# Decoder layer on one core: the choice of tokens for two chunks moved into cross-attention's drain, and the last norm split in three chains

## The chip, the cores and the metric

The kernel runs on one core of one Trainium2 chip. A core has TensorE (matrix multiplies and transposes, written to PSUM), VectorE, ScalarE, GpSimd, and SyncE, which issues the transfers. The metric is the device time of one execution in microseconds, the median of several. In the profile the engines are PE (PEld is its loading of weights), DVE, ACT, POOL and SP.

## The reference

x is (4, 1024, 256) and ctx (4, 64, 256), with 16 heads. Three sub-layers follow each other, each with a residual sum and a layer norm:

```python
x = layernorm(x + self_attention(x))
x = layernorm(x + cross_attention(x, ctx, ctx))
x = layernorm(x + ffn(x))

def ffn(x):                        # 32 experts x 4 sets = 128 columns (e, s)
    grouped = x.reshape(b, s // 32, 32, d)
    logits = einsum('bntd,des->bntes', grouped, Wc) + bc + tie     # tie: 0 to 1e-6 over the 32 tokens
    perm = (logits == max(logits, over the 32 tokens of the group))
    permuted = einsum('bntd,bntes->bnesd', grouped, perm)          # each column gets one token per group
    inner = relu(einsum('bnesd,esdf->bnesf', permuted, W1) + b1)
    result = einsum('bnesf,esdf->bnesd', inner, W2) + b2
    return einsum('bnesd,bntes->bntd', result, perm)
```

## The kernel before, in words

The 4096 rows of x lie in `x_all` as 32 tiles of 128 rows by 256, worked on in 8 chunks (`CHUNKS`) of 4 tiles (`CHUNK`), so a chunk has CW = 512 rows. The kernel is a row of phases. Each is a block in which every engine has its own hand-written list of instructions, in order, and semaphores between the lists; a block's end is a point that all engines reach before the next block starts. Since each list is in order, an instruction that waits holds everything behind it on its engine.

**`cross_attention_phase`** (its lists begin at `@block.sync`) works its chunks in a software pipeline. In iteration c of TensorE's list it makes the scores of chunk c (`scores`, four tiles, into the two score banks `SS[0]` and `SS[1]`, L1140), turns the normalised probabilities of chunks c and c - 1 (`turn_probs`, L1148, into the work banks `W[0]` and `W[1]`), and for chunk c - 1 makes the values (`values`, L1175) and the output projection (`output`, L1125). ScalarE makes the exponentials and copies PSUM out (`values_out`, L1257), and scales the rows with the norm's factors (`second_norm`, L1268). VectorE makes maxima, sums, the residual (`second_residual`, L1347), the statistics (L987) and the norm's factors (`norm`, L995 to L1002, a chain of small dependent instructions). GpSimd normalises the probabilities (L1420). Iteration 8 (`c == CHUNKS`) is the drain: there are no more scores, and what is left of chunk 7 goes through. SP loads W1 and then the four small router arrays at the end of its list.

**`route_phase`** chooses and gathers. For each chunk TensorE turns its rows (`turn_x`, L1526, into `T[0]` and `T[1]`), ScalarE copies them to `xT` (`rows_out`, L1616), TensorE makes the logits (`logits`, L1534, into `L`), VectorE chooses (`choose`: sum with bias and tie L1662, maximum L1667, comparison L1670, the result in `perm_all`), TensorE turns the choice (`turn_perm`, L1543), ScalarE copies it (`perm_rows`, L1627). ScalarE and VectorE split the rows into two half-precision parts (`high_part` L1621, `low_part` L1677). The gather (`gather`, L1558, two halves per chunk) multiplies both; its results are copied by ScalarE and VectorE (`taken`, L1607). After each four chunks comes the hidden layer (`hidden_layer`, L1578; L1689, L1637). TensorE's list begins:

```python
            turn_x(0)
            logits(0)
            turn_x(1)
            logits(1)
            pe.wait_ge(ident_ready, 1)
            turn_perm(0)
            turn_x(2)
            for c in range(CHUNKS):      # gather(c,0), turn_perm(c+1), logits(c+2), gather(c,1), turn_x(c+3)
```

**`combine_phase`** makes the second matrix (`outer`, L1811, L1817, copied at L1861) for one half of the columns at a time, turns the results (`turn`, L1825, copied at L1866), combines them by the choice (`combine`, L1835), and VectorE adds them to the rows (L1903) and takes statistics (L987), four tiles at a time. The last norm has its 32 tiles in `NORMS`, three ranges: tiles 0 to 15 and 16 to 27, whose factors GpSimd makes in two chains (`pool_norm_factors`, L1716 to L1731), and 28 to 31, whose factors VectorE makes. ScalarE scales tiles 0 to 27 (L1871), VectorE 28 to 31 (L1927). SP stores each chunk when its tiles are scaled (L1798).

Of the kernel before, what the change touches and what calls it, by code (L numbers as in the profile page):

```python
# [13 lines left out]
P = 128  # L14
# [966 lines left out]
NORM_LINKS = 4 + 11  # L981
# [23 lines left out]
def cross_attention_phase(nc, io, attn_scratch, x_all, w1, ident, router, early):  # L1005

    with ExitStack() as ctx:
# [28 lines left out]

        W = [psum(f"W{n}", [P, 2 * 512]) for n in range(2)]
# [44 lines left out]

        block = ctx.enter_context(nc.Block())

        @block.sync
        def _(sp):
# [26 lines left out]
        @block.tensor  # L1113
        def _(pe):
# [67 lines left out]

            for c in range(CHUNKS + 1):
# [3 lines left out]
                if before:  # L1187
# [3 lines left out]
                    turn_probs(c - 1, 3)  # L1191
                if now:
                    scores(c, 1)
# [116 lines left out]
        def _(dve):  # L1310
# [63 lines left out]

            for c in range(CHUNKS + 1):
                now, ahead, before = c < CHUNKS, c + 2 < CHUNKS, c >= 1
# [11 lines left out]
                if ahead:  # L1388
# [5 lines left out]
                if ahead:  # L1394
# [6 lines left out]
                norm(last, 0 if ahead else 1, 1 if before else 0)  # L1401
# [65 lines left out]
def route_phase(nc, io, x_all, w1, ident, router, perm_all, inner, w2, spare_words):  # L1467

    with ExitStack() as ctx:
# [12 lines left out]
        xT = spare_words[:, 0:2 * CW].rearrange("p (c t) -> p c t", c=2)  # L1482
        lg = spare_words[:, 2 * CW:3 * CW]
        gmax = sb("gmax", [P, CHUNK_GROUPS])
        perm = spare_words[:, 3 * CW:4 * CW].bitcast(F16).rearrange("p (n t e) -> p n t e", n=2, t=CHUNK)
# [32 lines left out]
        def _(pe):  # L1518
            def turn_x(c):
                wait(pe, xT_ready, c)  # L1520
# [9 lines left out]
            def logits(c):  # L1530
                pe.wait_ge(xT_ready, c + 1)
                wait(pe, perm_ready, c)
# [4 lines left out]
            def turn_perm(c):  # L1537
                pe.wait_ge(perm_ready, c + 1)
                pe.wait_ge(xT_ready, min(c + 2, CHUNKS))
# [24 lines left out]
            def hidden_layer(n):  # L1564
# [6 lines left out]
                elif piece == 1:  # L1571
                    pe.wait_ge(xT_ready, min((span + 1) * SPAN + 3, CHUNKS))
# [9 lines left out]

            turn_x(0)
            logits(0)
            turn_x(1)
            logits(1)
# [24 lines left out]
        def _(act):  # L1611
            def rows_out(c):
                act.wait_ge(turned, c + 1)
                wait(act, logits_done, c)
# [24 lines left out]
            rows_out(0)  # L1639
            high_part(0)  # L1640
            rows_out(1)
# [17 lines left out]
        def _(dve):  # L1659
            def choose(c):  # L1660
                dve.wait_ge(logits_done, c + 1)
# [4 lines left out]
                dve.wait_ge(lg_step, c * 2 + 1)  # L1666
                nc.vector.tensor_reduce(gmax[:], lg.rearrange("p (g t) -> p g t", t=GT), AX.X, ALU.max) \  # L1667
                    .then_inc(lg_step, 1)
                dve.wait_ge(lg_step, c * 2 + 2)
# [26 lines left out]
            choose(0)  # L1696
            low_part(0)
            choose(1)
# [35 lines left out]
def combine_phase(nc, x_all, w1, ident, perm_all, inner, w2, b2p, ones, out):  # L1734

    with ExitStack() as ctx:
# [10 lines left out]
        NORMS = ((0, TILES // 2), (TILES // 2, TILES - CHUNK), (TILES - CHUNK, TILES))  # L1747
# [121 lines left out]
        def _(act):  # L1869
            def scaled(t):  # L1870
                ins = nc.scalar.activation(x_all[:, t, :], x_all[:, t, :], ACT.Identity, scale=ln_r[:, t:t + 1],  # L1871
                                           bias=ln_m[:, t:t + 1])
                if t % CHUNK == CHUNK - 1:
# [153 lines left out]
```

## Time and profile before

| | us |
|---|---|
| median of three runs | 979.22 |
| lowest, highest | 977.39, 980.1 |
| the profiled execution | 987.94 |
| its span, first to last instruction | 986.1 |
| PE, ACT, DVE, POOL busy in it | 857.2, 746.7, 530.5, 242.9 |

TensorE's mean granted clock is 0.952 of full speed. The page also shows the span in 40 slices, each some 24.7 us, as tenths of busy time:

```profile
PE   5669999999999999998999988999998476569992
ACT  2349999989999889999999975788888545425457
PEclk9789999999999999999999997999999879869996
DMA  3235323211221132135400003111500040000004
```

A digit of 9 is 90% and more, a digit in PEclk is the granted clock. Cross-attention ends and the route phase starts in slice 32, near 788 us; the combine phase runs from 886 us.

### The profile page before, as it was taken

Reading aid. Unit: us, or ns where it says so; the run is one execution under the profiler, and the core shown is the slowest. Engines: PE = TensorE matmul, PEld = TensorE weight load, DVE = VectorE, ACT = ScalarE, POOL = GpSimd, SP = SyncE. Lnnn points to the kernel's source line nnn. Section 1 sums busy time; section 2 is a strip of 40 time slices with the busy share of each in tenths; the row PEclk is TensorE's granted clock in tenths of the full one; section 3 lists DMA queues with packets and bytes.
Section 4 is the critical chain, followed back from the end, with each engine's and each line's share of the span. In section 5 each row is a group of like instructions: output and inputs, shape, how many; then the busy total and the mean of one; then the engine's idle time right before and its main releaser. Section 6 shows DMA issues by size and latency. Waiting matters only on the chain. (4 is left out here: it accounts for less than half of the span.)

```text
span 986.1 us, 19366 instructions
## 1 busy us (share of the span) xinstructions
PE 857.2 (87%) x7708; PEld 404.8 (41%) x7708; DVE 530.5 (54%) x1116; ACT 746.7 (76%) x1125; POOL 242.9 (25%) x168
## 2 busy tenths in 40 slices
PE   5669999999999999998999988999998476569992
PEld 2422323332333223222333325666665344457771
DVE  7964435434443444441242326888888556526663
ACT  2349999989999889999999975788888545425457
POOL 4423202220222022137100005444553200000012
PEclk9789999999999999999999997999999879869996
DMA  3235323211221132135400003111500040000004
GB/s 126 77 102 162 81 57 86 75 29 49 76 72 32 50 76 61 32 103 147 128 7 12 7 17 107 44 44 44 199 1 1 0 172 2 3 3 3 2 2 171
DMA packets 92311, 60.70 MB, mean 62 GB/s; under 512 B 41008, under 2 KB 87984, under 8 KB 91824
## 3 DMA queue, kind: packets, MB, share of 16 engines
q1 hardware_dynamic: 92208, 59.28, 20.2%
q8 instruction: 70, 1.15, 0.5%
q14 instruction: 33, 0.27, 0.1%
HBM read 42.48 MB, written 16.78 MB: 60 GB/s over the span
## 5 line engine op out<-in xcount | busy, mean ns | idle before, releaser
L604 ACT ACTIVATE prob<-S 128x1024 f32<-128x1024 f32 x512 | 480.2, 1027 | 47.6 <-PE S L397 47.6
L411 PE MATMUL O<-prob,vall 128*32 128x512 f32 x2048 | 247.8, 602 | 0.0
L397 PE MATMUL S<-qst,kst 64*128 64x512 f16 x1024 | 167.8, 384 | 15.7 <-ACT prob L604 10.3
L397 PEld LDWEIGHTS S<-qst,kst 64*128 64x128 f16 x1024 | 35.2, 94 | 190.0 <-ACT prob L604 172.7
L411 PEld LDWEIGHTS O<-prob,vall 128*32 128x32 f32 x2048 | 53.7, 109 | 117.0 <-issue 111.2
L924 POOL TENSOR_TENSOR early<-early 128x1024 f32<-128x1024 f32 x11 | 21.9, 1988 | 272.3 <-DVE early L717 272.3
L1420 POOL TENSOR_TENSOR pn<-pr,rden 128x1024 f32<-128x1024 f32 x32 | 60.8, 1903 | 38.0 <-DVE rden L1344 38.0
L330 PE MATMUL X<-wqkv,early 128*128 128x256 f32 (+1 forms) x176 | 65.5, 505 | 2.7 <-DVE parts L686 2.7
L1413 POOL TENSOR_TENSOR x_all<-early 128x1024 f32<-128x1024 f32 x8 | 18.9, 2364 | 161.3 <-POOLq L76 117.5
L717 DVE COPY early<-X 128x512 f32<-128x512 f32 x22 | 15.2, 692 | 77.5 <-PE X L330 77.5
L731 DVE COPY oT<-O 128x512 f32<-128x512 f32 x32 | 22.0, 689 | 54.8 <-PE O L411 54.8
L737 DVE RECIPROCAL rden<-X 128x16 f32<-128x16 f32 x32 | 8.2, 257 | 78.1 <-PE X L418 78.1
L1320 DVE TENSOR_REDUCE mx<-SS 128x16 f32<-128x1024 f32 x32 | 38.9, 1216 | 12.6 <-PE SS L1140 12.6
L1866 ACT COPY w<-E 128x512 f32<-128x512 f32 x44 | 24.9, 587 | 24.2 <-PE E L1825 24.2
L931 POOL TENSOR_TENSOR ra<-ra,rb 128x1024 f32<-128x1024 f32 x16 | 37.6, 2351 | 22.2 <-DVE ra L663 21.9
L330 PEld LDWEIGHTS X<-wqkv,early 128*128 128x128 f32 x176 | 30.7, 189 | 28.9 <-issue 27.2
L1140 PE MATMUL SS<-early 64*128 64x256 f32 x256 | 38.7, 425 | 3.5 <-PEq L76 3.2
L1148 PE MATMUL W<-ident,pn 128*128 128x128 f32 x256 | 32.8, 276 | 7.7 <-DVE y L1347 4.0
L1241 ACT COPY pT<-W 128x1024 f32<-128x1024 f32 x32 | 31.6, 1014 | 10.1 <-PE W L1148 10.1
L1231 ACT ACTIVATE pr<-SS,less_mx 128x64 f32<-128x64 f32 x128 | 38.0, 353 | 0.8 <-DVE less_mx L1327 0.8
L330 PE MATMUL S<-wqkv,early 128*128 128x512 f32 (+1 forms) x80 | 32.6, 568 | 6.8 <-DMA wqkv<-in_w_qkv 6.3
L1825 PE MATMUL E<-ident,res 128*128 128x128 f32 x256 | 35.4, 284 | 3.1 <-ACT res L1861 3.1
(202 smaller groups left out, 1364.6 us busy)
## 6 DMA issues: line engine op xcount, KB each, us to landing
qk_parts<-parts SPq DMA_DIRECT2D x64, 128.0 KB, 2.0
kst<-qk_parts SPq DMA_DIRECT2D x128, 64.0 KB, 2.4
qst<-qk_parts SPq DMA_DIRECT2D x128, 64.0 KB, 2.4
attn_scratch<-attn SPq DMA_DIRECT2D x32, 128.0 KB, 2.1
w<-in_W SPq DMA_DIRECT2D x1, 4096.0 KB, 12.4
w<-in_W2T SPq DMA_DIRECT2D x1, 4096.0 KB, 13.1
out<-x_all SPq DMA_DIRECT2D x8, 512.0 KB, 2.8
at<-attn_scratch SPq DMA_DIRECT2D x24, 128.0 KB, 2.7
```

The lines of the kernel that those rows point to most:

```text
L330: return pe.matmul(bank, x_tile(p, u, ci), wqkv[:, ci, cols], start=(ci == 0), stop=(ci == 1))
L397: mm = pe.matmul(S[tile % 3][:, parity * QW:(parity + 1) * QW], kst[rows, b % 2, pair, kt * P:(kt + 1) * P], qst[rows, b % 2, pair, qh * Q ...
L411: mm = pe.matmul(O[h * VW:(h + 1) * VW, :], vall[:, (b * KT + kt) % VSLOTS, g * HG + h, :], prob[:, n % PROBS, h, :], start=(kt == 0), sto ...
L604: nc.scalar.activation(prob[:, n % PROBS, 2 * j:2 * j + 2, :].rearrange("p h q -> p (h q)"), S[tile % 3][:], ACT.Exp, scale=1.0 / (D ** 0. ...
L931: nc.gpsimd.tensor_tensor(ra[:, p % 2], ra[:, p % 2], rb[:], ALU.add).then_inc(rotated, 1)
L1140: mm = pe.matmul(SS[t % 2][:, col:col + TILE_HEADS * KC], qT[rows, g, t * P:(t + 1) * P], kept["kbd"][rows, c // 2, g].rearrange("p h k -> ...
L1148: mm = pe.transpose(W[PROB_BANK[t]][:, h * P:(h + 1) * P], pn[:, t, h * P:(h + 1) * P], ident[:])
L1231: ins = nc.scalar.activation(pr[:, t, head], SS[t % 2][:, head], ACT.Exp, bias=less_mx[:, j:j + 1], scale=float(D) ** -0.5, accum_out=tota ...
L1241: nc.scalar.copy(pT[:, :, t * P:(t + 1) * P], W[PROB_BANK[t]][:].rearrange("p (h q) -> p h q", q=P)) \
L1320: nc.vector.tensor_reduce(mx[:, t % 2, :], SS[t % 2][:].rearrange("p (h k) -> p h k", k=KC), AX.X, ALU.max).then_inc(max_ready, 1)
L1420: nc.gpsimd.tensor_tensor(pn[:, t, :].rearrange("p (h k) -> p h k", k=KC), pr[:, t, :].rearrange("p (h k) -> p h k", k=KC), rden[:, t, :, ...
L1825: mm = pe.transpose(turn_banks[k % 4][:, g * HALF_C:(g + 1) * HALF_C], res[:, 4 * k + g, :], ident[:])
```

## The change

First, the choice for chunks 0 and 1 (`CHOSEN = 2`) is taken out of the route phase and made in cross-attention. TensorE turns their rows into `SS[0]` and makes their logits in `SS[1]`. VectorE, not ScalarE, copies the turned rows. `xT`, `lg` and the places in `perm_all` lie in words of `early` whose contents are used up by then. The counts that the route phase waits for are lowered by two. Second, in the combine phase GpSimd's second chain covers tiles 16 to 23, VectorE's chain tiles 24 to 31; ScalarE scales up to tile 26 (`BY_ACT` = 27), VectorE tiles 27 to 31, so chunk 6 is made by both and SP waits for both.

```diff
+CHOSEN = 2
+def route_views(early):
+    return {"xT": early[:, 6144:7168].rearrange("p (c t) -> p c t", c=2), "lg": early[:, 7168:7680],
+            "perm_all": early[:, 0:2048].bitcast(F16)}
...
 # cross_attention_phase, SP
+            for dst, src in ((router["wc"], io["Wc"]), (router["b1"], io["b1"]), (router["bc"], io["bc"]),
+                             (router["tie"], io["tie"].to_broadcast([P, GT]))):
+                sp.dma_start(dst, src).then_inc(router_loaded, 16)
             sp.dma_start(w1[:].rearrange("p (c n) -> p c n", c=2), io["W1"].rearrange("p c e f -> p c (e f)")) \
                 .then_inc(w1_loaded, 16)
-            for dst, src in ((router["wc"], io["Wc"]), (router["b1"], io["b1"]), (router["bc"], io["bc"]),
-                             (router["tie"], io["tie"].to_broadcast([P, GT]))):
-                sp.dma_start(dst, src).then_inc(w1_loaded, 16)
-            sp.wait_ge(w1_loaded, 16 * 5)
+            sp.wait_ge(w1_loaded, 16)
...
 # TensorE
+            def turn_x(k):
+                pe.wait_ge(x2_ready, k + 1)
+                if k == 0:
+                    pe.wait_ge(z_ready, p_count(LAST, 2))
+                else:
+                    pe.wait_ge(rows_copied, k)
+                for ci in range(2):
+                    for t in range(CHUNK):
+                        mm = pe.transpose(SS[0][:, ci * CW + t * P:ci * CW + (t + 1) * P],
+                                          x_all[:, k * CHUNK + t, ci * P:(ci + 1) * P], ident[:])
+                mm.then_inc(rows_turned, 1)
+            def logits(k):
+                pe.wait_ge(rows_copied, k + 1)
+                if k == 0:
+                    pe.wait_ge(exp_done, p_count(LAST, BY_HEADS))
+                    pe.wait_ge(router_loaded, 16 * 4)
+                else:
+                    pe.wait_ge(chosen, k)
+                for ci in range(2):
+                    mm = pe.matmul(SS[1][:, 0:CW], router["wc"][:, ci, :], ahead["xT"][:, ci, :], start=(ci == 0),
+                                   stop=(ci == 1))
+                mm.then_inc(logits_made, 1)
...
                     turn_probs(c - 1, 3)
+                if c == CHUNKS:
+                    logits(0)
...
                     values(c - 1)
...
+                if c == CHUNKS:
+                    turn_x(1)
                 if before:
                     bank_free(pe, 0, 3, c)
                     output(c - 1)
+                if c == LAST:
+                    turn_x(0)
+                elif c == CHUNKS:
+                    logits(1)
...
 # VectorE
+            def rows_out(k):
+                dve.wait_ge(rows_turned, k + 1)
...
+                nc.vector.tensor_copy(ahead["xT"].rearrange("p c t -> p (c t)"), SS[0][:]).then_inc(rows_copied, 1)
+            def choose(k):
+                dve.wait_ge(logits_made, k + 1)
...
+                if c == CHUNKS:
+                    choose(0)
+                    rows_out(1)
                 if before:
                     second_residual(c - 1)
...
                     last = statistics(1, y2, taken["O"], c)
+                if c == LAST:
+                    rows_out(0)
                 dve.wait_ge(normalised, min(c + 1, CHUNKS) * CHUNK)
...
+            choose(1)
...
 # route_phase
-            turn_x(0)
-            logits(0)
-            turn_x(1)
-            logits(1)
             pe.wait_ge(ident_ready, 1)
...
-            rows_out(0)
             high_part(0)
-            rows_out(1)
             perm_rows(0)
...
-            choose(0)
             low_part(0)
-            choose(1)
             low_part(1)
...
 # combine_phase
-        NORMS = ((0, TILES // 2), (TILES // 2, TILES - CHUNK), (TILES - CHUNK, TILES))
+        NORMS = ((0, TILES // 2), (TILES // 2, TILES - 2 * CHUNK), (TILES - 2 * CHUNK, TILES))
+        BY_ACT = TILES - CHUNK - 1
...
-                if k < CHUNKS - 1:
-                    sp.wait_ge(normed, k + 1)
-                else:
-                    sp.wait_ge(normed_dve, 1)
+                sp.wait_ge(normed, min(k, CHUNKS - 2) + 1)
+                if k >= CHUNKS - 2:
+                    sp.wait_ge(normed_dve, k - CHUNKS + 3)
...
-            for t in range(8, TILES - CHUNK):
+            for t in range(8, BY_ACT):
                 if t == NORMS[1][0]:
                     act.wait_ge(factors_pool, 2)
+                elif t == NORMS[2][0]:
+                    act.wait_ge(factors, 1)
                 scaled(t)
...
-            for t in range(*NORMS[2]):
+            for t in range(BY_ACT, TILES):
```

## Rows read from the trace of the kernel before

**Rows 1.** The page: its head, and a row of the DMA issues.
```profile
span 986.1 us, 19366 instructions
...
out<-x_all SPq DMA_DIRECT2D x8, 512.0 KB, 2.8
```

**Rows 2.** Timeline, TensorE, 740 to 800: start, duration, instruction, [idle before <-releaser].
```profile
767.42 1.97 PE L1148 MATMUL W<-ident,pn 128*128 128x128 f32 x16 [3.97 <-DVE y L1347]
...
773.07 1.92 PE L1175 MATMUL W<-pT,early 128*32 128x512 f32 x16 [1.19 <-ACT pT L1241]
776.21 3.69 PE L1125 MATMUL W<-early,oT 128*128 128x256 f32 x16 [1.22 <-ACT oT L1257]
788.35 1.94 PE L1526 MATMUL T<-ident,x_all 128*128 128x128 f32 x8 [8.45 <-PEq L1007]
791.46 3.78 PE L1534 MATMUL L<-early,wc 128*128 128x512 f32 x4 [1.16 <-ACT early L1616]
```

**Rows 3.** Timeline, VectorE, 740 to 800 us.
```profile
770.70 0.17 DVE L995 TENSOR_TENSOR mv<-stats 128x4 f32<-128x4 f32 x1 [0.76 <-POOL pn L1420]
...
779.94 1.23 DVE L1347 TENSOR_TENSOR y<-W,x_all 128x1024 f32<-128x1024 f32 x1 [6.01 <-PE W L1125]
...
795.28 0.75 DVE L1662 SCALAR_TENSOR_TENSOR early<-L,router_rows 128x512 f32<-128x512 f32 x1 [6.70 <-PE L L1534]
...
796.78 0.69 DVE L1670 TENSOR_TENSOR early<-early,gmax 128x512 f16<-128x512 f32 x1
```

**Rows 4.** Timeline, ScalarE, 740 to 800 us.
```profile
785.98 2.07 ACT L1268 ACTIVATE x_all<-y,ln_m,ln_r 128x256 f32<-128x256 f32 x4 [7.94 <-DVE ln_m L1002]
790.33 1.07 ACT L1616 COPY early<-T 128x512 f32<-128x512 f32 x2 [2.28 <-PE T L1526]
791.29 1.07 ACT L1621 ACTIVATE xp<-x_all 128x1024 f16<-128x1024 f32 x1
```

**Rows 5.** Timeline, TensorE, 800 to 850 us.
```profile
800.77 1.06 PE L1526 MATMUL T<-ident,x_all 128*128 128x128 f32 x8 [0.77 <-ACT early L1627]
801.76 0.62 PE L1558 MATMUL G<-early,xp 32*128 32x128 f16 x32
...
803.31 1.94 PE L1534 MATMUL L<-early,wc 128*128 128x512 f32 x4
...
808.83 0.63 PE L1558 MATMUL G<-early,xp 32*128 32x128 f16 x32 [2.00 <-DVE taken_x L1607]
...
816.72 1.04 PE L1558 MATMUL G<-early,xp 32*128 32x128 f16 x32 [1.94 <-DVE taken_x L1607]
...
824.59 0.63 PE L1558 MATMUL G<-early,xp 32*128 32x128 f16 x32 [2.00 <-DVE taken_x L1607]
...
830.90 1.83 PE L1578 MATMUL HB<-taken_x,w 128*32 128x64 f32 x114 [1.94 <-DVE taken_x L1607]
```

**Rows 6.** Timeline, ScalarE, 800 to 850 us.
```profile
800.04 0.59 ACT L1627 COPY early<-T 128x512 f16<-128x512 f16 x1 [2.30 <-PE T L1543]
...
801.87 1.07 ACT L1616 COPY early<-T 128x512 f32<-128x512 f32 x2 [0.29 <-PE T L1526]
```

**Rows 7.** Timelines of the tail, 945 to 987 us: ScalarE, GpSimd, VectorE.
```profile
968.94 4.55 ACT L1871 ACTIVATE x_all<-x_all,ln_m,ln_r 128x256 f32<-128x256 f32 x9
975.71 6.00 ACT L1871 ACTIVATE x_all<-x_all,ln_m,ln_r 128x256 f32<-128x256 f32 x12 [2.22 <-POOL ln_m L1731]
...
969.05 0.23 POOL L1716 TENSOR_TENSOR mv<-stats 128x12 f32<-128x12 f32 x1 [6.92 <-DVE stats L987]
...
960.23 1.41 DVE L987 BATCH_NORM_STATS2 stats<-x_all 128x6 f32<-128x256 f32 x4
...
975.11 1.39 DVE L1927 TENSOR_SCALAR x_all<-x_all,ln_r,ln_m 128x256 f32<-128x256 f32 x4
```

**Rows 8.** Windows: busy us and instructions of each engine, granted clock, DMA share, GB/s.
```profile
core 0: us, PE busy (x) PEld busy (x) DVE busy (x) ACT busy (x) POOL busy (x), PEclk, DMA share, GB/s
782.00:783.00 1.00, 0.00 (x0) 0.00 (x0) 0.90 (x5) 0.00 (x0) 0.00 (x0) 0.76 0.00 0
```

**Rows 9.** Timeline, TensorE, 945 to 987 us.
```profile
963.78 1.97 PE L1825 MATMUL E<-ident,res 128*128 128x128 f32 x8
```

More of the change, by code:

```diff
@@ L1373, in norm @@
                              (both(ln_r), both(ln_t), both(ln_h)), both(ln_m)).then_inc(factors, 1)
+            def rows_out(k):
+                dve.wait_ge(rows_turned, k + 1)
+                if k == 0:
+                    dve.wait_ge(full["x1T"], b_count(LAST))
+                    dve.wait_ge(out_bias_added, CHUNKS)
+                else:
+                    dve.wait_ge(logits_made, k)
+                nc.vector.tensor_copy(ahead["xT"].rearrange("p c t -> p (c t)"), SS[0][:]).then_inc(rows_copied, 1)
+            def choose(k):
+                dve.wait_ge(logits_made, k + 1)
+                if k == 0:
+                    dve.wait_ge(full["S"], p_count(LAST, CHUNK - 1))
+                    dve.wait_ge(full["proj"], a_count(LAST))
+                nc.vector.scalar_tensor_tensor(
+                    out=ahead["lg"].rearrange("p (g t) -> p g t", t=GT),
+                    in0=SS[1][:, 0:CW].rearrange("p (g t) -> p g t", t=GT), scalar=router["bc"][:, 0:1],
+                    in1=router["tie"][:, None, :].to_broadcast([P, CHUNK_GROUPS, GT]), op0=ALU.add, op1=ALU.add) \
+                    .then_inc(choice_step, 1)
+                dve.wait_ge(choice_step, 2 * k + 1)
+                nc.vector.tensor_reduce(gmax[:], ahead["lg"].rearrange("p (g t) -> p g t", t=GT), AX.X, ALU.max) \
+                    .then_inc(choice_step, 1)
+                dve.wait_ge(choice_step, 2 * k + 2)
+                nc.vector.tensor_tensor(ahead["perm_all"][:, k * CW:(k + 1) * CW].rearrange("p (g t) -> p g t", t=GT),
+                                        ahead["lg"].rearrange("p (g t) -> p g t", t=GT),
+                                        gmax[:, :, None].to_broadcast([P, CHUNK_GROUPS, GT]), ALU.is_equal) \
+                    .then_inc(chosen, 1)
             for c in range(CHUNKS + 1):
-                now, ahead, before = c < CHUNKS, c + 2 < CHUNKS, c >= 1
+                now, coming, before = c < CHUNKS, c + 2 < CHUNKS, c >= 1
                 if now:
@@ L1387, in _ @@
                     sums(c, 1)
-                if ahead:
+                if coming:
                     first_residual(c + 2)
@@ L1399, in _ @@
                     last = statistics(1, y2, taken["O"], c)
+                if c == LAST:
+                    rows_out(0)
                 dve.wait_ge(normalised, min(c + 1, CHUNKS) * CHUNK)
-                norm(last, 0 if ahead else 1, 1 if before else 0)
+                norm(last, 0 if coming else 1, 1 if before else 0)
+            choose(1)
         @block.gpsimd
@@ L1464, with route_phase @@
 PIECE_QUADS = QUADS // PIECES
-def route_phase(nc, io, x_all, w1, ident, router, perm_all, inner, w2, spare_words):
+def route_phase(nc, io, x_all, w1, ident, router, perm_all, inner, w2, ahead, spare_words):
     with ExitStack() as ctx:
@@ L1519, in turn_x @@
             def turn_x(c):
-                wait(pe, xT_ready, c)
+                wait(pe, xT_ready, c - CHOSEN)
                 wait(pe, perm_out, c - 1)
@@ L1530, in logits @@
             def logits(c):
-                pe.wait_ge(xT_ready, c + 1)
-                wait(pe, perm_ready, c)
+                pe.wait_ge(xT_ready, c + 1 - CHOSEN)
+                wait(pe, perm_ready, c - CHOSEN)
                 for ci in range(2):
@@ L1612, in rows_out @@
             def rows_out(c):
-                act.wait_ge(turned, c + 1)
-                wait(act, logits_done, c)
+                act.wait_ge(turned, c + 1 - CHOSEN)
+                wait(act, logits_done, c - CHOSEN)
                 for ci in range(2):
```

33 lines of the change are left out of this document (19 added, 14 removed).

## The prediction

> **What bounds the kernel now.** I read the page first. Its span is 986.1 us [rows 1], and its slices show two places where no engine is full: around 770 to 800 us, where cross-attention runs out and the route phase starts, and after 970 us, where the last norm is made. A share of the whole span says nothing there, so I went on to the timelines of the engines in these two stretches.
>
> At the first place the timeline of TensorE shows one chunk's chain alone [rows 2]: the last probabilities are turned until 771.88 (773.07 less 1.19 of idling), the values follow at 773.07, the output projection at 776.21, and it ends at 779.90. VectorE takes the residual from 779.94 [rows 3], then statistics and factors; ScalarE scales the rows from 785.98 to 788.05 [rows 4]; the route phase's first instruction comes 0.3 us behind that, at 788.35 [rows 2]. There a second chain starts from nothing: rows of chunk 0 turned, copied, logits, choice, the same for chunk 1, and at 801.76 the first gather [rows 5]. These 13.4 us hold none of the gathers that the phase is made for. From there each chunk takes the time from its first gather to the next chunk's: 7.07, 7.89, 7.87 and 6.31 us, from the starts 801.76, 808.83, 816.72, 824.59 and 830.90 (the last is the hidden layer).
>
> At the second place ScalarE ends last [rows 7]: it scales tiles 7 to 15 until 973.49, waits 2.22 us for GpSimd's factors and scales tiles 16 to 27 until 981.71. From there to the end of the span are 4.4 us of storing. GpSimd's second chain of factors starts at 969.05 after 6.92 us of idling: it waited for the statistics of tiles 24 to 27, though those of tiles 20 to 23 ended at 961.64.
>
> **Part 1: rows, logits and choice of chunks 0 and 1 move into cross-attention's drain.** I place each moved instruction in the old timeline. The costs: eight transposes 1.94 us at half clock [rows 2] and 1.06 at full [rows 5]; one chunk's logits 3.78 [rows 2] and 1.94 [rows 5]; the three instructions of a choice run from 795.28 to 797.47, 2.19 us [rows 3]. VectorE's copy of a chunk's turned rows (128x1024 from PSUM) has no row; ScalarE makes it in two pieces now [rows 4]. I take VectorE's sum of the same size from PSUM, 1.23 us [rows 3]; bounds 1.07, ScalarE's time, and twice that.
>
> Rows of chunk 0 stand behind the output projection of chunk 6, in a hole of 3.97 us before 767.42 [rows 2]: hidden even at half clock. VectorE's copy of them starts at 769.94, in its wait of 0.76 us for GpSimd before the norm [rows 3], and ends at 771.2, so that norm comes 0.5 us late, at most 1.4. Queued behind it is only the choice below; ScalarE wants the factors after its copy of the values, more than a microsecond later. Nobody waits.
>
> Logits of chunk 0 stand on TensorE between turned probabilities and values. TensorE has been busy up to there, so I take full clock: 771.88 + 1.94, less the overlap of neighbours of some 0.1, is 773.7, and the 1.19 us in which it waited for ScalarE's copy hide the most of it. The values start some **0.55 us late**; bounds 0 and, at half clock, 2.4. Behind them in TensorE's queue are the values, the output and thereby the last norm: it is on the path.
>
> Rows of chunk 1 (1.06) stand between values and output, in the wait of 1.22 us for ScalarE [rows 2]: nothing, at most 0.7 at half clock. VectorE's first choice and second copy (2.19 + 1.23) start at 774.4 or so and end at 777.9; the last residual, queued behind, waits for the output until 780.5: 2.6 us of slack. Logits of chunk 1 run behind the output, 780.4 to 782.4, beside VectorE's norm: nothing. The last choice starts when the factors are ready, 785.9 + 0.55, and ends at 788.7; ScalarE's scaling ends at 788.6. The route phase starts at 789.0, **0.65 us late**, and the choice is the last to end.
>
> The four router loads go ahead of the 4 MB of W1 on SP's queue, whose 4 MB pass in the slices around 700 us; nothing in this phase reads W1. Their new wait on TensorE costs nothing.
>
> In the route phase, ScalarE's first high part (0.97 to its successor's start, 1.07 long [rows 4]) and its copy of the first turned choice (0.59 [rows 6]) come first; the turn of that choice and VectorE's low part (it has 2 us) fit beside them. So the rows of chunk 2 are turned from 789.0 + 0.97 + 0.59 + 0.1 = 790.65. From there the old links, with the clock at half: 1.98 until ScalarE copies (788.35 to 790.33 [rows 2, 4]), 1.07 for the copy, 0.37 until logits as from 802.94 to 803.31 [rows 5, 6] and 0.18 more for the turn at half clock, the logits L, then choice and gathered halves until the next chunk's gather as before, 808.83 - 803.31 - 1.94 = 3.58 [rows 5]. That is 7.18 + L, with L from 1.94 to 3.78. TensorE has little rest from 790.65 on and its clock should rise in that stretch, as it did from the first logits to the second; I take the middle, 2.9. The second chunk's gather comes at 790.65 + 10.1 = **800.7** (799.8 to 801.6) instead of 808.83. Gain **8.1 us**, from 7.2 to 9.0, net of the 0.65 above.
>
> The clock in it: the granted clock falls within 782 to 783 [rows 8], TensorE having had no work since 779.90, and the first turns and logits of the route phase take their half-clock times. In the new kernel TensorE rests from 782.4 to 789.2, over twice as long as these 2.9 us, so the clock is down again, and the turns and logits that used to bring it up are gone: chunk 0 pays. If it stayed up, turned rows and logits would be 0.9 us faster each and the gain about 9.9. The Trainium skill, "TensorE: Matmul & The Clock Gate", section "Why this matters for your kernels", says that a pause between bursts of matmuls puts the engine back to half rate. That speaks against this part: with it the gain is the 8.1 above, without it 9.9.
>
> **Part 2: three chains of factors.** GpSimd's second chain covers tiles 16 to 23 and needs only the statistics that ended at 961.64; its first chain ended at 962.13 (969.05 less 6.92 [rows 7]). Its 6.7 us (969.05 to 975.71) then end at 968.8, ahead of ScalarE's tile 16 at 973.49: the wait of 2.22 us goes. VectorE's chain covers eight tiles instead of four and ends at 975.1 as now; ScalarE reaches tile 24 only at 973.49 + 8 x 0.49 = 977.4, so the chain could grow by 2.3 us unseen. ScalarE's spacing is 0.49 us (6.00 less 0.6 for the last, by 11); it now has 11 tiles, 16 to 26, and ends at 973.49 + 10 x 0.49 + 0.6 = **979.0**, not 981.71. VectorE has five tiles at 0.35 each from 975.11, to 976.9. Gain **2.7 us**. Late next are the stores: the last two go out together as before, and the one ahead of them has a lead of 1.5 us instead of 2.05, where a store takes 2.8 to land [rows 1]. Some of that overlap may cost, up to 0.5: gain 2.2 to 2.7.
>
> **The sum.** 8.1 + 2.7 = 10.8 us off the profiled run's 987.94: 977.1. That run lies 8.7 above the median of the three plain ones, 979.22; the terms are waits and single instructions that don't grow with it, so I take the same 10.8 off: 968.4.
>
> **Rivals.**
> (a) The clock is kinder: chunks 1 and 2 took 7.89 and 7.87 us where chunk 3 took 6.31 [rows 5], and the gather at 816.72 took 1.04 us where others take 0.62. A shifted start may spare both: 2 x 1.57 = 3.1 less, 965.3. For it: the work of these chunks is chunk 3's. Against: it fell twice here.
> (b) The clock is less kind: chunk 0 starts at half clock, and two more chunks than before stay or fall there: 971.5. For it: 7.9 us of turns and logits ahead of the first gather are gone. Against: chunk 3 was back at 6.31 behind two slow ones.
> (c) The drain pays more: chunk 0's logits run at half clock, or wait for VectorE's copy, 2.4 instead of 0.55, and the rows of chunk 1 hold the output by 0.7: 971.0.
> (d) Part 1 doesn't do what it says: the route phase keeps its first gather because its order still waits for rows or choice of chunk 0. Only part 2 is left, 976.5. Against: behind the moved steps the first gather waits for copies of ScalarE alone.
> (e) Slower, by one mechanism: the clock in the last phase, where results are turned and combined. Eight transposes took 1.97 us at half clock [rows 9], 1.06 at full [rows 5], 0.9 more for a pair of tiles, and there are 32 pairs. Should the shifted pauses leave it at half clock there, it outweighs the 10.8 from the 12th pair on; all 32 give 997. Against it: TensorE hardly rests in that phase.
>
> **How the numbers follow.** Forecast 0.55; (a) 0.17; (b) 0.14; (c) 0.06; (d) 0.04; (e) 0.02; 0.02 for what I don't see. The predicted time is the likeliest case's, 968.4. The range takes in (a), (b) and (c) with the bounds of the terms: 964.8 to 972.6. A measurement of this kernel tells about 0.3%, 2.9 us, from no change, so faster means below 976.3: forecast and (a) to (c) all lie there with 0.92, and half of the unseen. Faster 0.93, within 0.04 (d), slower 0.03.
>
> **What would show it.** In the changed trace: turned rows of chunk 0 ahead of 767.4; the values 0.5 us behind 773.07; the route phase's first instruction near 789.0, its first gather near 792.5 and the second chunk's near 800.7; GpSimd's second chain directly behind the first, ScalarE without an idle stretch from tile 7 to tile 26, and the end near 975.3. The prediction is wrong if the values come over 2 us late, if the gathers of chunks 0 and 1 lie more than 10 us apart, or if more than three chunks of the route phase take 7.8 us.

## The result, and the profile after

The changed kernel took **975.2 us** (median of 8 runs, 970.9 to 977.8); the kernel before, beside it, 982.58 (8 runs, 977.4 to 986.5). The ratio is 0.9909, 95% interval 0.9883 to 0.9934: 8.9 us faster, 6.5 to 11.5. The first three of the 8 runs of before are the three that the prediction knew; the other five have a median of 983.57. The direction was forecast, and the gain of 10.8 lies inside the interval; the time lies 6.8 us above the forecast and 2.6 above the range. The profiled run took 975.69, its span is 973.8 where before it was 986.1.

TensorE's timeline of the changed kernel, in the stretch that answers to [rows 2, 5]:

```profile
763.23 1.04 PE L1203 MATMUL SS<-ident,x_all 128*128 128x128 f32 x8
767.36 4.44 PE L1159 MATMUL W<-ident,pn 128*128 128x128 f32 x24 [3.09 <-DVE y L1391]
772.03 1.09 PE L1159 MATMUL W<-ident,pn 128*128 128x128 f32 x8 [0.23 <-ACT pT L1285]
772.96 1.88 PE L1215 MATMUL SS<-early,wc 128*128 128x512 f32 x4
774.77 1.92 PE L1186 MATMUL W<-pT,early 128*32 128x512 f32 x16
776.63 1.09 PE L1203 MATMUL SS<-ident,x_all 128*128 128x128 f32 x8
777.92 3.69 PE L1136 MATMUL W<-early,oT 128*128 128x256 f32 x16 [0.20 <-ACT oT L1301]
...
790.37 0.61 PE L1620 MATMUL T<-ident3h,early 128*128 128x128 f16 x4 [7.04 <-DVE ident3h L1766]
791.65 1.97 PE L1603 MATMUL T<-ident,x_all 128*128 128x128 f32 x8 [0.68 <-ACT early L1700]
793.55 1.04 PE L1635 MATMUL G<-early,xp 32*128 32x128 f16 x32
794.78 0.40 PE L1620 MATMUL T<-ident3h,early 128*128 128x128 f16 x4 [0.19 <-ACT early L1689]
795.02 1.94 PE L1611 MATMUL L<-early,wc 128*128 128x512 f32 x4
...
800.53 0.63 PE L1635 MATMUL G<-early,xp 32*128 32x128 f16 x32 [2.00 <-DVE taken_x L1680]
...
801.33 3.63 PE L1611 MATMUL L<-early,wc 128*128 128x512 f32 x4
```

The rows of chunk 0 (L1203, 763.23) are hidden in the hole. The turned probabilities start at 767.36 as before, but 24 of them take 4.44 us: the clock fell within this stretch, which it had not done in the trace of before. The logits follow (L1215) and the values start at 774.77 instead of 773.07. Rows of chunk 1 fit ahead of the output, which waits 0.20 us for ScalarE. The route phase starts at 790.1 instead of 788.35, turns the rows of chunk 2 at half clock (1.97), gathers for the first time at 793.55, also at half clock (1.04), and is at full clock with the turned choice of chunk 1 (0.40) and the logits (1.94). The gathers of the second chunk start at 800.53; before, 808.83. In that second chunk the clock falls once more: its logits take 3.63 us (801.33), and the chunk 8.01 instead of 6.3.

VectorE's timeline answers to [rows 3]:

```profile
769.80 1.21 DVE L1426 COPY early<-SS 128x1024 f32<-128x1024 f32 x1
...
777.75 1.23 DVE L1426 COPY early<-SS 128x1024 f32<-128x1024 f32 x1 [0.67 <-PE SS L1203]
...
789.07 0.69 DVE L1442 TENSOR_TENSOR early<-early,first_gmax 128x512 f16<-128x512 f32 x1
```

The copy of the turned rows, which had no row before, takes 1.21 and 1.23 us. The last choice ends at 789.76, as does ScalarE's scaling. The tail, as in [rows 7], with TensorE's last matmuls ahead (then ScalarE, GpSimd, VectorE):

```profile
959.69 0.43 PE L1904 MATMUL E<-w 128*32 128x128 f32 x8 [0.51 <-ACT w L1935]
...
959.50 9.95 ACT L1940 ACTIVATE x_all<-x_all,ln_m,ln_r 128x256 f32<-128x256 f32 x20
...
952.64 0.21 POOL L1785 TENSOR_TENSOR mv<-stats 128x8 f32<-128x8 f32 x1
...
958.84 0.20 POOL L1800 TENSOR_TENSOR ln_m<-mv,ln_r 128x8 f32<-128x8 f32 x1
...
965.70 1.70 DVE L1998 TENSOR_SCALAR x_all<-x_all,ln_r,ln_m 128x256 f32<-128x256 f32 x5
```

GpSimd's second chain follows the first at once and ends at 959.04; ScalarE scales 20 tiles without a pause, to 969.45; VectorE's five end at 967.40. From TensorE's last matmul to ScalarE's end are 9.33 us (960.12 to 969.45), 12.16 before (969.55 to 981.71), where TensorE's last row is

```profile
969.12 0.43 PE L1835 MATMUL E<-w 128*32 128x128 f32 x8 [0.50 <-ACT w L1866]
```

### The profile page after: what moved, and what is told of

It reads as the page before. It is cut to its first block and busy times, and to the rows that moved or that the text cites. A ratio compares the mean times of both kernels' runs of the same rounds, so it can differ in the third digit from the quotient of the medians.

```text
span 973.8 us, 19366 instructions
## 1 busy us (share of the span) xinstructions
PE 854.2 (88%) x7708; PEld 402.3 (41%) x7708; DVE 533.7 (55%) x1119; ACT 744.0 (76%) x1120; POOL 242.8 (25%) x168
## 5 line engine op out<-in xcount | busy, mean ns | idle before, releaser
L717 DVE COPY early<-X 128x512 f32<-128x512 f32 x22 | 15.2, 692 | 77.9 <-PE X L330 77.8
## 6 DMA issues: line engine op xcount, KB each, us to landing
w<-in_W SPq DMA_DIRECT2D x1, 4096.0 KB, 14.8
```

## The experiments

All comparisons are with the kernel before, run on the same chip in five rounds. Since two executions of one kernel differ by some microseconds, I read the place of a difference in stages of the traces. "Turned" is the start of TensorE's turned probabilities of the last chunk (767.36 above), "route" VectorE's first instruction of the route phase (790.08 in the changed kernel), "g0" and "g1" TensorE's first gathers of chunks 0 and 1, "hidden" its first matmul of the hidden layer, and that layer's length is counted to the next gather. Each number is the difference of two such start times, in us.

| trace | turned to route | route to g1 | chunks 0 to 3 | turned to hidden | first hidden layer | turned to end of span |
|---|---|---|---|---|---|---|
| before | 20.9 | 20.5 | 7.07 7.89 7.87 6.31 | 63.5 | 14.7 | 218.7 |
| tail_only | 22.3 | 20.8 | 7.06 7.51 6.39 6.32 | 63.3 | 15.2 | 213.1 |
| before_filled | 22.1 | 20.7 | 7.06 6.31 6.32 6.31 | 61.7 | 12.3 | 213.1 |
| changed | 22.7 | 10.5 | 6.98 8.01 6.32 7.93 | 55.4 | 15.0 | 206.4 |
| both_again | 22.7 | 10.5 | 6.98 8.01 6.31 7.94 | 55.4 | 14.4 | 205.6 |
| choice_only | 22.7 | 10.5 | 6.98 7.84 7.93 6.32 | 55.3 | 14.4 | 205.4 |
| logits_twice | 24.1 | 10.5 | 6.99 8.00 6.32 7.93 | 56.8 | 14.8 | 208.4 |
| tail_later | 22.8 | 10.5 | 6.98 7.97 6.31 7.95 | 55.4 | 14.4 | 203.5 |
| fill_rest | 22.3 | 10.7 | 8.12 6.31 6.31 6.32 | 52.0 | 12.7 | 198.2 |
| fill_loop | 21.4 | 10.5 | 6.98 6.32 6.31 6.31 | 50.8 | 12.3 | 199.3 |
| fill_all | 21.4 | 11.9 | 8.40 6.32 6.31 6.31 | 52.2 | 13.1 | 202.3 |
| loop_tail | 22.7 | 10.5 | 6.99 6.31 6.57 6.31 | 52.4 | 12.6 | 198.6 |
| rest_tail | 22.3 | 9.6 | 6.99 7.91 6.31 6.31 | 52.5 | 12.3 | 196.9 |
| rest_loop_tail | 22.8 | 9.6 | 6.98 6.31 6.32 6.31 | 51.3 | 12.4 | 196.7 |
| fill_big | 21.4 | 11.9 | 8.39 6.31 6.32 7.93 | 53.8 | 12.6 | 201.1 |
| shift_early | 21.4 | 11.9 | 8.42 6.31 6.31 7.94 | 53.9 | 12.4 | 200.8 |

**both_again: the changed kernel once more, nothing edited.**

> The changed kernel itself once more, beside the kernel before. Theory A (the saving is a sum of shortened waits, 8.1 us from the early choice and 2.7 from the tail; what the first comparison showed beyond or short of it is the clock): ratio 0.989, between 0.986 and 0.992, and the medians of both kernels may lie anywhere in 970 to 986 while their distance stays at 9 to 12 us. Theory B (the early choice costs part of its gain in cross-attention's drain each time): ratio 0.992 or more. In the trace A expects the hidden layer of the first four chunks 8 us earlier than the 830.90 of before; chunks of the route phase that take 7.9 us instead of 6.3 should not be the same ones as in the first trace of this kernel.

Median 975.01 (967.8 to 981.3), before 983.34 (11 runs): ratio 0.9903, 0.9863 to 0.9944, so 9.5 us. The interval alone leaves B (0.992 or more) open. The trace speaks for A: turned to hidden is some 8 us shorter than before. That other chunks would be slow was a miss; the same ones were, 1 and 3.

**choice_only and tail_only: each part alone.** choice_only is the changed kernel with the combine phase of before; tail_only is the kernel before with

```diff
-        NORMS = ((0, TILES // 2), (TILES // 2, TILES - CHUNK), (TILES - CHUNK, TILES))
+        NORMS = ((0, TILES // 2), (TILES // 2, TILES - 2 * CHUNK), (TILES - 2 * CHUNK, TILES))
+        BY_ACT = TILES - CHUNK - 1
```

and the lines of the diff that belong to it.

> Only the early choice; the combine phase as before. Theory A: 8.1 us less than before, ratio 0.9917 (0.989 to 0.994); the tail keeps its 12.6 us from TensorE's last instruction to ScalarE's end. Theory B: 5 us or less. The first gather of chunk 1 near 800.6.

> Only the three chains of factors and the shared last rows; cross-attention and route phase as before. Both theories: 2.7 us less, ratio 0.9972 (0.995 to 0.999). In the trace ScalarE's end comes 9.8 us behind TensorE's last instruction, 12.6 before. If the two parts hinder each other, their two savings sum to more than the changed kernel's.

choice_only: ratio 0.9931 (0.9901 to 0.9961), 6.8 us; tail_only: 0.9990 (0.9964 to 1.0016), 1.0 us, from 3.5 faster to 1.6 slower. Both intervals hold what was forecast (8.1 and 2.7), and the sum, 7.8, agrees with the 8.9 and 9.5 of both together. In the traces the choice does its full share: turned to hidden 55.3 with it and 63.3 without. The tail does 2.0 to 2.8 us: last matmul to ScalarE's end is 9.35 us with the new tail (966.51 to 975.86), 11.37 in choice_only and 12.16 in before. The wait for GpSimd's factors that it takes away was 1.42 us in choice_only and 2.22 in before:

```profile
965.08 6.00 ACT L1940 ACTIVATE x_all<-x_all,ln_m,ln_r 128x256 f32<-128x256 f32 x12 [1.42 <-POOL ln_m L1800]
```

tail_only has before's cross-attention, and its TensorE shows what no trace had shown when I predicted:

```profile
767.10 4.50 PE L1148 MATMUL W<-ident,pn 128*128 128x128 f32 x24 [3.98 <-DVE y L1347]
771.83 1.09 PE L1148 MATMUL W<-ident,pn 128*128 128x128 f32 x8 [0.22 <-ACT pT L1241]
774.11 1.92 PE L1175 MATMUL W<-pT,early 128*32 128x512 f32 x16 [1.19 <-ACT pT L1241]
...
789.40 1.94 PE L1526 MATMUL T<-ident,x_all 128*128 128x128 f32 x8 [8.46 <-PEq L1007]
```

The clock falls in this drain too. Turned to route takes 22.3 us, not the 20.9 of the trace that I worked from. The changed kernel's 22.7 is thus **0.4 us** more, not 1.8.

**logits_twice: one suspected cost doubled.**

```diff
-                for ci in range(2):
+                for _ in range(2 if k == 0 else 1):
+                    for ci in range(2):
```

> The logits of chunk 0 in the drain are made twice, with the same result. If they are on the path that sets the end, as the prediction had it, the values start 1.9 us later than in the changed kernel, and so does the route phase; 1.9 us slower, ratio against before 0.991. If TensorE has slack there, the route phase starts at the same time, within 0.3 us.

Ratio 0.9925 (0.9897 to 0.9953): by the times it is not told from the changed kernel's 0.9903 to 0.9909, so the traces have to decide. TensorE's timeline:

```profile
767.61 5.38 PE L1159 MATMUL W<-ident,pn 128*128 128x128 f32 x32 [3.08 <-DVE y L1392]
772.82 3.60 PE L1216 MATMUL SS<-early,wc 128*128 128x512 f32 x8
776.35 1.92 PE L1186 MATMUL W<-pT,early 128*32 128x512 f32 x16
...
791.95 0.61 PE L1621 MATMUL T<-ident3h,early 128*128 128x128 f16 x4 [7.04 <-DVE ident3h L1767]
```

From the end of the turned probabilities (772.99) to the values are 3.36 us; in the changed kernel 1.65 (773.12 to 774.77). So 1.7 of the added 1.7 us (3.60 less 1.88) reach the values, and turned to route grows by 1.3, the rest being a clock that fell later here. The logits are on the path beyond the first microsecond that ScalarE's copy hides.

**fill_rest: TensorE kept at work in its rest.** Behind the logits of chunk 1:

```diff
+                    for n in range(WARM):      # 48
+                        pe.transpose(SS[0][:, n % 4 * P:(n % 4 + 1) * P], x_all[:, n % CHUNK, 0:P], ident[:])
```

> 48 needless transposes (6.4 us at full clock) behind the logits of chunk 1 in cross-attention, while VectorE makes the last norm; the result is the same. Clock theory (chunk 0 of the route phase pays for TensorE's rest of 7 us): granted clock 1.00 at the first turns, rows of chunk 2 turned in 1.06 instead of 1.97, first gather 0.62 instead of 1.04, and the gather of chunk 1 comes 9.5 us behind the phase's first instruction instead of 10.45: 0.9 us faster than the changed kernel. Rival (ScalarE and VectorE set the start of that phase): 10.45 stays. Both: the clock may fall in a later chunk instead and take it back.

Ratio **0.9846** (0.9804 to 0.9888), median 968.23: by the ratios some 6 us better than the changed kernel, where 0.9 was expected.

```profile
782.68 5.40 PE L1259 MATMUL SS<-ident,x_all 128*128 128x128 f32 x48
...
791.15 1.09 PE L1606 MATMUL T<-ident,x_all 128*128 128x128 f32 x8 [0.88 <-ACT early L1703]
792.18 0.93 PE L1638 MATMUL G<-early,xp 32*128 32x128 f16 x32
...
793.81 2.90 PE L1614 MATMUL L<-early,wc 128*128 128x512 f32 x4
```

On the start this trace agrees with the clock theory: rows of chunk 2 turned in 1.09, the first gather 2.6 us behind the phase's start (789.59) and not 3.5. But the clock fell in chunk 0 (logits 2.90) and took that back. The 6 us came from elsewhere: chunks 1 to 3 all at 6.3 (turned to hidden is 3.4 us shorter than in the changed kernel), and a first hidden layer of 12.7 instead of 15.0 us, which I had not expected from anything.

**fill_loop and fill_all: needless work in the route phase's waits.** `spare` is the bank that only the hidden layer uses.

```diff
+            def fill(n):
+                for i in range(n):
+                    pe.transpose(spare[:, i % 4 * P:(i % 4 + 1) * P], x_all[:, i % CHUNK, 0:P], ident[:])
...
+                elif c + 2 >= CHUNKS:
+                    fill(8)
                 gather(c, 1)
...
+                fill(10)
```

fill_all has this, fill_rest's 48, and 20 more transposes into `W[1]` behind the turned rows of chunk 0.

> In the route phase TensorE fills its wait at the end of each chunk with ten needless transposes (1.3 us at full, 2.7 at half clock) into a free bank, and with eight more where chunks 6 and 7 have no logits; the result is the same. Clock theory (chunks of 7.9 us and the slow stretch from 850 to 870 are half clock that TensorE's own idling brings): all chunks with logits take 6.3 to 6.6 us, clock at 1.00 from 800 to 880, and 4 to 7 us less than the changed kernel, ratio to before 0.984. Rival (the time of a chunk is set by copies and choice whatever the clock, and needless work only delays): 1 us slower than the changed kernel or more, ratio 0.991 or more.

> Both fills, and 20 more transposes in the hole of 3.1 us ahead of the last turned probabilities in the drain, where the clock fell in five of six traces. Clock theory: turned probabilities to values 6.1 us instead of 7.4, chunk 0 as in fill_rest, the rest as in fill_loop; 7 to 9 us less than the changed kernel, ratio 0.981, and the spread of executions narrower than the 13 us of the changed kernel. Rival: no better than fill_loop.

fill_loop: 0.9852 (0.9815 to 0.9890), median 969.13, 967.8 to 972.5. The first gathers of chunks 1 to 3 on its TensorE timeline:

```profile
798.52 0.63 PE L1635 MATMUL G<-early,xp 32*128 32x128 f16 x32 [0.90 <-DVE taken_x L1687]
...
804.84 0.63 PE L1635 MATMUL G<-early,xp 32*128 32x128 f16 x32 [0.85 <-DVE taken_x L1687]
...
811.15 0.63 PE L1635 MATMUL G<-early,xp 32*128 32x128 f16 x32 [0.82 <-DVE taken_x L1687]
```

These chunks take 6.3 us each, the last as well (table). In the table five kernels have the filled loop, and none of their chunks 1 to 3 takes more than 6.57 us; of the 11 without it, ten have one or two of 7.5 to 8.0. So the slow chunks come from TensorE's own idling, and the clock theory holds. The gain is not all the clock's, since the hidden layer is shorter here too, 12.3 us. fill_all: 0.9834 (0.9795 to 0.9873), median 969.45, 965.5 to 972.0; the extra fills gain nothing that can be told. Turned to values went to 6.1 us as expected, but fill_loop has 6.1 with nothing in the hole, so that is not shown to be the fill's work. And the 48 transposes in the rest, the same as in fill_rest, did not keep the clock up:

```profile
790.87 1.97 PE L1608 MATMUL T<-ident,x_all 128*128 128x128 f32 x8 [0.88 <-ACT early L1712]
792.77 1.04 PE L1640 MATMUL G<-early,xp 32*128 32x128 f16 x32
```

The first gather is 3.5 us behind the phase's start again, and chunk 0 took 8.40. fill_rest's early gather is thus one trace of two with that fill.

**tail_later: the wait for the first factors.**

```diff
-        BY_ACT = TILES - CHUNK - 1
+        BY_ACT = TILES - CHUNK - 3
...
-                    if c == 1 and k >= 24:
-                        if k == 24:
+                    if c == 1 and k >= 28:
+                        if k == 28:
```

with `scaled(k - 28)`, and the loop behind it from tile 4.

> The changed kernel with ScalarE's first scaled tile behind four more of its copies (from the 28th turned tile on instead of the 24th), and VectorE scaling seven tiles instead of five. In the traces ScalarE waits 3.1 us for the first factors, and TensorE then 2.5 us for ScalarE's copy. Theory A (this wait is on the path of the tail): ScalarE copies in it, TensorE's pause goes, ScalarE's end comes 1.9 us earlier by four copies of 0.48 and 1.0 us by two tiles less: 2.9 us less than the changed kernel, ratio 0.9875. Rival (VectorE's statistics and chain set the end instead): VectorE ends last and the gain is 1 us or less.

Ratio 0.9898 (0.9853 to 0.9942): no difference from the changed kernel that can be told. In the trace turned to end is 2.1 to 2.9 us shorter than in the changed kernel's two traces, with the same chunks. TensorE's pause of 2.5 us is gone; ScalarE still ends last (967.77), VectorE at 965.38, so the rival is wrong as well.

**before_filled: the fills without the change.** fill_loop's edit in the kernel before.

> The kernel before with fill_loop's needless transposes alone, nothing of the change. Clock theory: what fill_loop gained on the changed kernel comes from the clock and not from the change, so the kernel before gains the same 5 to 7 us: ratio 0.994, chunks 1 and 2 at 6.3 us. Rival (the filling only repairs what the change spoilt): ratio 1.000 or more.

Ratio 0.9965 (0.9938 to 0.9991), 12 runs: 3.4 us faster, 0.9 to 6.1. Chunks 1 and 2 take 6.3 us, and the rival (1.000 or more) is out, though the gain is below the 5 to 7 expected but for the interval's end. Slow chunks are no work of the change. The trace's hidden layer is 12.3 us where before's is 14.7, so the gain has that part as well.

**loop_tail, rest_loop_tail, rest_tail: together.** They join the edits above, all with the later tail; the last two have 58 transposes in the rest, rest_loop_tail also `fill(6)` ahead of the route phase's first `turn_x`.

> fill_loop and tail_later together. If the gains are separate stretches they add: fill_loop had 0.9852, tail_later ended 1.3 us closer behind the combine phase's start than the changed kernel, so 0.984. Rival: both repair the same pauses, no better than 0.985.

> The rest in cross-attention's end filled with 58 transposes instead of 48 and six more at the start of the route phase, the loop filled, the later tail. In fill_rest and fill_all the clock fell after all, within chunk 0, which then took 8.1 and 8.4 us. Clock theory: with the gap at the phase's start down to about 1 us it stays up, chunk 0 takes 6.3 to 7 us behind an early first gather, ratio 0.981. Rival (that fall comes from the idling of chunk 0 itself): chunk 0 again 8 us or more, ratio 0.984.

> The rest filled with 58 transposes and the later tail, no filling in the loop. fill_rest had chunks 1 to 3 at 6.31 us without any filling of them, 0.9846. If that was its doing and not luck, this gives 0.983 and again chunks of 6.3 us; if it was luck of the clock, chunks of 7.9 us come back and the ratio is 0.987 or more.

loop_tail 0.9844 (0.9804 to 0.9884), median 968.82; rest_loop_tail 0.9820 (0.9783 to 0.9858), 965.72; rest_tail **0.9810** (0.9772 to 0.9847), 966.45, 962.4 to 967.6. With the longer fill the clock stayed up through chunk 0 in both: route to g1 9.6 us, chunk 0 at 7.0. rest_tail had one slow chunk of 7.91 and was as fast as rest_loop_tail, so its own expectation, in both branches, is wrong: the filled loop isn't what its time hangs on. These two are the fastest versions, by some 18 us on before and, by the ratios, some 9 on the changed one.

**fill_big and shift_early: clock, or the number of instructions?** fill_big fills the rest with six matmuls instead of 48 transposes; shift_early has the 48 at the head of TensorE's list in cross-attention.

```diff
+                    for n in range(WARM):      # 6
+                        pe.matmul(SS[0][:, 0:CW], ident[:], x_all[:, 0:2, :].rearrange("p t c -> p (t c)"),
+                                  start=True, stop=True)
```

> The rest in cross-attention's end filled with 6 needless matmuls of 128x512 (12 matmul records, 5.6 us at full clock) instead of fill_rest's 48 transposes. Clock theory: as fill_rest, first gather 2.6 us behind the phase's start, 5 to 6 us less than the changed kernel, ratio 0.985. Issue theory (fill_rest's gain came from where the pauses of TensorE's own issue fall): the early first gather stays, but the first hidden layer takes 14.4 to 15 us as in the unfilled kernels, not 12.7, and the ratio is 0.988 to 0.990.

> The same 48 needless transposes as in fill_rest, but at the head of TensorE's list in cross-attention, far ahead of the drain; TensorE rests in the drain as in the changed kernel. Clock theory: first gather 3.5 us behind the phase's start as in the changed kernel, hidden layer 14.4 to 15 us, no gain, ratio 0.990 or more since the transposes cost up to 5 us where they stand. Issue theory: first hidden layer 12.3 to 12.8 us as in fill_rest, with its pauses 66 matmuls later or fewer of them.

fill_big 0.9866 (0.9835 to 0.9897), median 972.08; shift_early 0.9915 (0.9884 to 0.9946), 975.90. Its turned probabilities start at 773.04, 5.7 us later than in the changed kernel's trace, for the transposes ahead (the other 15 traces have 765.45 to 770.04). Neither kept the clock: first gather 3.5 us behind the phase's start in both. Yet both have the short hidden layer, 12.6 and 12.4 us; for shift_early that is what the issue theory expected and the clock theory did not. The layer's timeline in the changed kernel, in shift_early, in fill_big and in fill_rest:

```profile
822.79 1.83 PE L1655 MATMUL HB<-taken_x,w 128*32 128x64 f32 x114 [2.00 <-DVE taken_x L1680]
826.40 0.38 PE L1655 MATMUL HB<-taken_x,w 128*32 128x64 f32 x12 [1.77 <-issue]
...
826.62 1.78 PE L1655 MATMUL T<-taken_x,w 128*32 128x64 f32 x113
830.23 0.37 PE L1655 MATMUL T<-taken_x,w 128*32 128x64 f32 x11 [1.82 <-issue]
```

```profile
828.71 1.17 PE L1659 MATMUL T<-taken_x,w 128*32 128x64 f32 x66
831.11 1.04 PE L1659 MATMUL T<-taken_x,w 128*32 128x64 f32 x59 [1.24 <-issue]
```

```profile
821.04 1.66 PE L1659 MATMUL T<-taken_x,w 128*32 128x64 f32 x102
823.84 0.58 PE L1659 MATMUL T<-taken_x,w 128*32 128x64 f32 x25 [1.14 <-issue]
```

```profile
819.24 3.31 PE L1658 MATMUL HB<-taken_x,w 128*32 128x64 f32 x128 [1.89 <-DVE taken_x L1683]
...
824.43 1.17 PE L1658 MATMUL HB<-taken_x,w 128*32 128x64 f32 x66
827.22 1.04 PE L1658 MATMUL HB<-taken_x,w 128*32 128x64 f32 x59 [1.62 <-issue]
```

In each fence the rows in front of a pause ("issue") count matmuls. A pause comes once in 128 matmuls, each with a weight load. The first pause in the changed kernel comes behind 114 matmuls of the layer; with 48 matmuls more on TensorE's list it is at 66 of the second piece, and with 12 more at 102 of it: 114 less 48 and less 12 (a piece has 128). So its place goes by the count of instructions ahead. The other traces agree: with 4, 40, 58, 104 and 108 matmuls more, a pause comes behind 110, 74, 56, 10 and 6.

The pause that would come in the first piece, at 66 in shift_early and at 102 in fill_big, doesn't show at all. Why is open: with 4 matmuls more (logits_twice) it comes, behind 110, after the same 2.00 us of waiting for VectorE. The layer has four pauses in before and in the changed kernel's two traces, 6.3 to 6.8 us in sum, and three in shift_early and fill_big, 4.4 and 4.6 us, the first of them shorter than the others (1.24 and 1.14). These 1.6 to 2.4 us are most of the difference between layers of 14.4 to 15.0 and of 12.4 to 12.6. In fill_rest the first piece ran at half clock (3.31 us for 128 matmuls, 1.99 in fill_big), and only two pauses are left, 3.4 us. fill_big was made to leave the short layer out and moved the pauses far enough all the same, so that the issue theory's own number (14.4 to 15) is wrong. That the place of the pauses sets the length of the layer is shown. Of fill_rest's 6 us it is some 2; the rest is in the chunks ahead.

## Why the prediction was wrong, step by step

**The level: this step failed.** "I take the same 10.8 off: 968.4" took the median of three runs, 979.22, as the kernel's time, and the range was made of terms alone. The five other runs of the kernel before have a median of 983.57, and in the later comparisons it is 983.34, 983.60, 982.76 and 985.57. The three runs were low by 3.5 to 6.4. Against the 983.57 that is 4.4 of the miss of 6.8: from there the same sum gives 972.8. The other 2.4 are the gain, 8.4 between these medians where 10.8 was forecast; the ratio's interval reaches to 11.5, so no term can be blamed for it by the times, and the traces show some 8 us ahead of the hidden layer and 2.0 to 2.8 in the tail, so 10 to 10.9. The range held three cases of the clock and nothing for the level. Why the three runs were low is not shown: of 56 other runs only one, 979.99, lies below the highest of them, 980.1, so the usual scatter of some 10 us hardly explains it.

**The drain.** Values late by 0.55 was forecast: the comparison with the same clock, tail_only, gives 0.46 (1.65 less 1.19 from the end of the turned probabilities), and logits_twice shows the price of more. Route phase late by 0.65: 0.4 against tail_only, 0.6 against before_filled (22.7 less 22.1). But the start at 789.0 was missed by 1.1 us, since I took full clock because "TensorE has been busy up to there", and the trace of before is an exception in this: of the 15 traces in the table whose drain has no fill in its hole, 11 take over 22 us from turned to route. Where the clock stayed up (fill_loop, fill_big, shift_early) it is 21.4, against 20.9 in before: 0.5, where 0.65 was forecast. Hidden rows, the copy (1.21 to 1.23 for 1.23 forecast), choice and slack were right.

**The route phase.** First gather 3.5 us behind its start, as forecast. The clock was down at the start, as forecast: behind a rest of 7.04 us the turned choice took 0.61 and the turned rows 1.97. That agrees with the rule cited in the prediction from the Trainium skill ("TensorE: Matmul & The Clock Gate", section "Why this matters for your kernels"), by which a pause between bursts of matmuls puts the engine back to half rate. But the clock was back for the first logits in both traces of the changed kernel and in choice_only, logits_twice and tail_later: L is 1.94, the lower bound, not the middle of 2.9. A later rise occurs too: 3.21 us in shift_early, which then takes 8.4 us for chunk 0. The gather of chunk 1 was put at 800.7 and came at 800.53; two errors of a microsecond cancel there, and the gain on this axis, 8.3 where 8.1 was forecast, is luck in part. Against tail_only, whose clock fell in the drain as the changed kernel's did, the second chunk's gather comes 9.9 us earlier (22.3 + 20.8 less 22.7 + 10.5).

**The tail.** 2.7 was forecast. It is 2.8 against the trace of before (12.16 to 9.33) and 2.0 against choice_only (11.37 to 9.35), with no idle stretch and storing of 4.35 us as before. By the times, it is not told from nothing.

**The rivals.** (a) and (b): two slow chunks of the first four before, two after, chunks 1 to 3 together 22.1 and 22.3 us, so between these two traces the clock decided nothing there. tail_only has one, and 20.2 us: against it the changed kernel pays 2.0 us, which is (b)'s mechanism, though from one trace. (c): the drain lost 1.8 us against the trace, of which 0.4 to 0.6 is the change's. (d) is ruled out by choice_only. (e) did not come: the granted clock is 1.00 in every ten microseconds from 890 to 950 in the trace of the changed kernel. None of the three signs of being wrong that the prediction named showed: the values came 1.7 us late, the first two chunks' gathers lie 6.98 us apart, and two chunks were slow.

## What to carry to other kernels

A forecast in absolute time needs room in its range for the kernel's level and not for the change alone: here three runs lay 3 to 6 us below the level of over fifty later ones, more than most terms of the sum. Moving a serial start of one phase into the drain of the phase ahead was worth in the traces what the rows said (some 8 us; 6.8 by the times, 3.8 to 9.7), and its price was found by placing each instruction in the in-order list. One trace shows one course of the clock: compare stages over several traces before a difference of a microsecond or two is given to an edit, and look whether an edit has also moved the pauses of issue.

## What the runs showed of the hardware that was not expected

**Pauses of issue lie at fixed counts.** One comes in 128 matmuls with their weight loads, 0.5 to 2.0 us each in the first hidden layer, and instructions added ahead move them one for one. The transfers of the changed kernel between 822 and 838 us show something small at the same spacing (moved bytes in 40 slices of 0.4 us, 9 or 10 slices apart where the pauses are 3.8 us apart, and the queue of instructions):

```profile
GB/s 0 0 0 0 41 0 0 0 0 0 0 0 0 0 41 0 0 0 0 0 0 0 0 41 0 0 0 0 0 0 0 0 41 0 0 0 0 0 0 0
...
q8 instruction: 4, 0.07, 1.9%
```

Each of the four transfers begins 0.7 to 1.0 us ahead of a pause.

The Trainium skill, "Runtime: NRT & Kernel Launch", section "Instruction fetch mechanics", says that an engine's instructions are refilled in blocks of 256 and that crossing to the next is mostly hidden. The spacing agrees, 128 matmuls and 128 weight loads; that it is hidden doesn't hold in this layer, where 256 instructions take some 2 us and the pause adds up to 2. The measurement decides. That the refill is the cause is argued from this agreement, and from fill_rest, where the piece at half clock shows no pause; no run here changed the refill itself.

**Needless work pays.** 58 transposes whose result nobody reads, in a wait of 7 us, together with the later tail go with some 9 us less than the changed kernel. In the two traces with 58 the clock stayed up through chunk 0; with 48, and with fill_big's six matmuls, it was down at the start or fell within the chunk. How much of that is the clock (0.9 us at the start of the route phase, 1.6 for each chunk spared) and how much the moved pauses (some 2 us in the first hidden layer) differs from trace to trace, and stays open for the sum.
